# Making one of the one-hots of a table-building loop on ScalarE, and moving 24 gathers to a later stage

## The chip, the cores and the metric

The kernel runs on one core of one Trainium2 chip. The metric is device time in microseconds (us) from the start to the end of one launch. The kernel before takes 3689.09 us, the median of three runs (3686.71 to 3693.25).

## The reference

Four layers of a graph network over 50,000 nodes of 64 features and 25,000 edges `src`, `dst`, with `dst` sorted. Each layer normalizes the rows (and clips them at zero), does its own work over the edges, and adds the result to the rows:

```python
edge_index = jnp.stack([src, dst])
h = jnp.maximum(_layernorm(x, axis=-1), 0.0)
x = x + _L0_gnn_ref(h, edge_index)        # standard deviation over a node's incoming messages
...
x = x + _L1_gnn_ref(h, edge_index, edge_attr_64, ...)   # attention, 5 heads, two layernorms
...
x = x + _L2_gnn_ref(h, src, dst, edge_weight, 50000)    # weighted sum of h[dst] into rows src
...
x = x + _L3_gnn_ref(h, src, dst, L3_gnn_W, L3_gnn_b)    # sum scaled by degrees, matmul, relu
```

Layer 3 needs the number of edges that leave each node; layers 0 to 3 need to know, for each node, whether and where it stands among the destinations. Both are in a table that the stage of this change builds.

## The kernel before

The edges are laid out as 200 tiles of 128 (`NT` = 200, one edge per partition, tile number on the free axis). Only rows that edges touch need the edge work; a node that is nobody's destination depends on its own row alone, and a dense pass over all 50,000 rows computes those. The program is a sequence of stages. Each is a function that opens a block with a part for each engine, and ends with a barrier of all engines, so a stage ends when the last engine's part of it ends. The stages around the change are, in order:

- `setup`: loads indices and weights, transposes the edge columns into the layout above (`srcF`, `dstF`, and the integer forms `srcG`, `dstG`).
- `tables`: builds `TAB`, for each node its out-degree and the place of its row among the destinations. A node number n is split into a high part (125 blocks, padded to 128) and a low part (400 within a block). For each tile of 128 edges VectorE makes five one-hot tiles in f16: two of 400 columns for the low parts of source and destination (L551, in `ohl`), one of 128 columns for the high part of the source (L553, in `ohh` at place 0), and two of 128 for the high part of the destination, weighted by tile number and by partition (L555, L557). TensorE multiplies high by low, three f16 matmuls of 400 columns a tile (L577), and accumulates all 200 tiles in PSUM. Two tiles make a turn's half: VectorE waits on `s_fr` until the buffer half is free (two halves, so it may run one pair of tiles ahead), TensorE waits on `s_oh`. After 100 pairs VectorE copies the sums to `TAB` (L564 to L566) and SyncE stores them to `RT` in DRAM (L521). ScalarE has no part in the stage. GpSimd, beside all this, issues gathers (L480): `XS_EARLY` = 112 of the 200 indirect DMAs that fetch the rows of `x` for the sources of one tile each, and then waits for their landing.
- `dense`: the pass over all nodes, on VectorE, ScalarE, TensorE and SyncE. GpSimd, independently of it, issues 200 gathers `RO<-RT` (out-degree and place, per edge), the other `XS_DENSE` = 88 gathers of `XS`, and `XD_DENSE` = 56 gathers of `XD` (rows of the destinations), all through the helper `gather_tiles` at L480, in this order, and then waits for all their landings.
- a short block of VectorE (`after_gather`, L1109 to L1121) that works out indices from `RO`.
- `first_messages`: layer 0's first pass over `XS`; GpSimd issues 72 more gathers of `XD` beside it. Many further stages follow.

GpSimd's part is unrolled: each gather is its own instruction, in program order. The loops of VectorE and TensorE in `tables` are hardware loops of two pairs of tiles per turn (`TURNS` = 50). No planner is involved; the order is the one written.

In this kernel the wait of TensorE for a pair of tiles is `pe.wait_ge(s_oh, c + 1)`, that of VectorE for a free half is `dve.wait_ge(s_fr, c + 1)`, where `s_fr` starts at 2.

Of the kernel before, what the change touches and what calls it, by code (L numbers as in the profile page):

```python
# [10 lines left out]
def gnn_program(nc, x, src, dst, edge_attr, edge_weight, Wl, bl, Wr, br, We, att, conv_bias,  # L11
# [11 lines left out]
    ALU = mybir.AluOpType  # L23
    ACT = mybir.ActivationFunctionType
# [6 lines left out]
    P = 128  # L31
    G = 8
    NT = 200
# [32 lines left out]
    def sb_in(stack, name, shape, dt=f32):  # L66
        return stack.enter_context(nc.sbuf_tensor(name, shape, dt))

    def ps_in(stack, name, shape, dt=f32):
        return stack.enter_context(nc.psum_tensor(name, shape, dt))  # L70

    def sem(name):
        s = nc.alloc_semaphore(name)
        phase_sems.append(s)
        return s
# [3 lines left out]
    def phase():  # L79

        phase_sems.clear()
        stack = ExitStack()

        def end():
            nc.clear_and_free_semaphores(list(phase_sems))
            nc.all_engine_barrier()  # L86
        stack.callback(end)
        return stack
# [64 lines left out]
    with top:  # L153
# [317 lines left out]
        setup()  # L471


        XS_EARLY, XS_DENSE = 112, 88
        XD_DENSE, XD_FIRST = 56, 128

        def gather_tiles(pool, to, table, index, lo, hi, bound, s):
# [7 lines left out]
        def tables():  # L485
            st = phase()
            with st:
                t = lambda name, shape, dt=f32: sb_in(st, name, shape, dt)
                iN = t("iN", [P, NN], i32); loI = t("loI", [P, NN], f16)
                iH = t("iH", [P, P], i32); hiI = t("hiI", [P, P], f16)  # L490
                iT = t("iT", [P, NT], i32); iP = t("iP", [P, NT], i32)
                room = borrowed(XD)
                tnum = room([P, NT]); pnum = room([P, NT])
                hi32 = t("hi32", [P, NT], i32)
                hi = room([P, 2, NT]); lo = room([P, 2, NT]); tmp = room([P, NT])
                U = 2
                ohl = t("ohl", [P, 2, U, 2, NN], f16)
                ohh = t("ohh", [P, 2, U, 3, P], f16)
                pT = ps_in(st, "pT", [P, 3, 512])
                s_z = sem("tb_zero"); s_y = sem("tb_yzero"); s_rt = sem("tb_rows"); s_xs = sem("tb_xs")  # L500
                s_tab = sem("tb_tab")
                s_i = sem("tb_iota"); s_oh = sem("tb_onehots"); s_fr = sem("tb_free"); s_t = sem("tb_tables")
                TURNS = NT // U // 2
                with nc.Block() as block:
                    @block.gpsimd
                    def _(pool):
                        pool.iota(iN[:, :], [[1, NN]], channel_multiplier=0)
                        pool.iota(iH[:, :], [[1, P]], channel_multiplier=0)
                        pool.iota(iT[:, :], [[1, NT]], base=1, channel_multiplier=0)
                        pool.iota(iP[:, :], [[0, NT]], channel_multiplier=1).then_inc(s_i, 1)  # L510
                        last_row = pool.to_reg(N - 1)
                        gather_tiles(pool, XS, x, srcG, 0, XS_EARLY, last_row, s_xs)
                        pool.wait_ge(s_xs, 16 * XS_EARLY)

                    @block.sync
                    def _(sp):
                        sp.wait_ge(s_z, 1)
                        zeros = M[:, :, :].rearrange("p t d -> p (t d)")[:, 0:2 * D]
                        sp.dma_start(TT[N + NT * P:N + ER].rearrange("(p k) d -> p (k d)", k=2), zeros).then_inc(s_y, 16)
                        sp.wait_ge(s_tab, 1)  # L520
                        sp.dma_start(RT.rearrange("(p n) k -> p n k", p=NP), TAB[0:NP]).then_inc(s_rt, 16)  # L521
                        sp.wait_ge(s_y, 16)
                        sp.wait_ge(s_rt, 16)

                    @block.vector
                    def _(dve):
                        step = Steps(dve, "tb_dve")
                        step(dve.memset(M[:, :, :], 0.0))
                        dve.sem_inc(s_z, 1)
                        dve.wait_ge(s_i, 1)  # L530
                        dve.tensor_copy(loI[:, :], iN[:, :])
                        dve.tensor_copy(hiI[:, :], iH[:, :])
                        dve.tensor_copy(tnum[:, :], iT[:, :])
                        step(dve.tensor_copy(pnum[:, :], iP[:, :]))

                        for k, f in enumerate((srcF, dstF)):
                            step(dve.tensor_scalar(tmp[:, :], f[:, :], (1.0 - NN) / 2, 1.0 / NN, ALU.add, ALU.mult))
                            step(dve.tensor_copy(hi32[:, :], tmp[:, :]))
                            step(dve.tensor_copy(hi[:, k, :], hi32[:, :]))
                            step(dve.tensor_scalar(tmp[:, :], hi[:, k, :], -float(NN), None, ALU.mult))  # L540
                            step(dve.tensor_tensor(lo[:, k, :], tmp[:, :], f[:, :], ALU.add))
                        step(dve.tensor_tensor(tnum[:, :], tnum[:, :], repF[:, :], ALU.mult))
                        step(dve.tensor_tensor(pnum[:, :], pnum[:, :], repF[:, :], ALU.mult))

                        def body(i, u):
                            c = i * 2 + u
                            dve.wait_ge(s_fr, c + 1)
                            for j in range(U):
                                t_ = c * U + j
                                for k in range(2):  # L550
                                    dve.tensor_scalar(ohl[:, u, j, k, :], loI[:, :], lo[:, k, bass.ds(t_, 1)],  # L551
                                                      None, ALU.is_equal)
                                dve.tensor_scalar(ohh[:, u, j, 0, :], hiI[:, :], hi[:, 0, bass.ds(t_, 1)],  # L553
                                                  None, ALU.is_equal)
                                dve.tensor_scalar(ohh[:, u, j, 1, :], hiI[:, :], hi[:, 1, bass.ds(t_, 1)],  # L555
                                                  tnum[:, bass.ds(t_, 1)], ALU.is_equal, ALU.mult)
                                last = dve.tensor_scalar(ohh[:, u, j, 2, :], hiI[:, :], hi[:, 1, bass.ds(t_, 1)],  # L557
                                                         pnum[:, bass.ds(t_, 1)], ALU.is_equal, ALU.mult)
                            last.then_inc(s_oh, 1)
                        with dve.Fori(0, TURNS) as i:  # L560
                            body(i, 0)
                            body(i, 1)
                        dve.wait_ge(s_t, 1)
                        dve.tensor_copy(TAB[:, :, 1], pT[:, 0, 0:NN])  # L564
                        step(dve.tensor_scalar(TAB[:, :, 0], pT[:, 2, 0:NN], float(NT), None, ALU.mult))
                        step(dve.tensor_tensor(TAB[:, :, 0], TAB[:, :, 0], pT[:, 1, 0:NN], ALU.add))  # L566
                        dve.sem_inc(s_tab, 1)

                    @block.tensor
                    def _(pe):  # L570
                        pe.sem_inc(s_fr, 2)
                        def body(i, u, first=False, stop=False):
                            c = i * 2 + u
                            pe.wait_ge(s_oh, c + 1)
                            for j in range(U):
                                for n, (a, b) in enumerate(((0, 0), (1, 1), (2, 1))):
                                    last = pe.matmul(pT[:, n, 0:NN], ohh[:, u, j, a, :], ohl[:, u, j, b, :],  # L577
                                                     start=first and j == 0, stop=stop and j == U - 1)
                            last.then_inc(s_fr, 1)
                            return last  # L580
                        body(0, 0, first=True)
                        body(0, 1)
                        with pe.Fori(1, TURNS - 1) as i:
                            body(i, 0)
                            body(i, 1)
                        body(TURNS - 1, 0)
                        body(TURNS - 1, 1, stop=True)
                        pe.wait_ge(s_fr, 2 * TURNS + 2)
                        pe.sem_inc(s_t, 1)

        tables()
        tab_st.close()

# [1869 lines left out]
```

## Time and profile before

| what | value |
|---|---|
| median of three runs | 3689.09 us (3686.71 to 3693.25) |
| the profiled execution, its own time | 3703.07 us |
| its span, first to last instruction | 3701.4 us |
| busy: PE / DVE / ACT / POOL | 2176.4 / 2457.1 / 876.0 / 2081.9 us |
| granted TensorE clock over the span | 0.773 |
| stage `tables`, first gather to first gather of `dense` | 47.11 to 294.42 us |
| stage `dense`, first gather to the block behind it | 294.42 to 791.04 us |

PE is TensorE, PEld its weight load, DVE VectorE, ACT ScalarE, POOL GpSimd, SP SyncE. Busy time is a sum over instructions; instructions of one engine can overlap in the record, so the distance between starts, not the duration, says what one costs in a stream. "issue" behind a bracket is time in which the engine waited for nothing that the profile shows. A name such as `XD` can stand for a tile that borrows its room (the index columns `hi`, `lo`, `tnum` and `pnum` of `tables` lie in `XD`, the work tiles of `dense` in `M`).

### The profile page before, as it was taken

Reading aid. Unit: us, or ns where it says so; the run is one execution under the profiler, and the core shown is the slowest. Engines: PE = TensorE matmul, PEld = TensorE weight load, DVE = VectorE, ACT = ScalarE, POOL = GpSimd, SP = SyncE. Lnnn points to the kernel's source line nnn. Section 1 sums busy time; section 2 is a strip of 40 time slices with the busy share of each in tenths; the row PEclk is TensorE's granted clock in tenths of the full one; section 3 lists DMA queues with packets and bytes.
Section 4 is the critical chain, followed back from the end, with each engine's and each line's share of the span. In section 5 each row is a group of like instructions: output and inputs, shape, how many; then the busy total and the mean of one; then the engine's idle time right before and its main releaser. Section 6 shows DMA issues by size and latency. Waiting matters only on the chain. (4 is left out here: it accounts for less than half of the span.)

```text
span 3701.4 us, 51227 instructions
## 1 busy us (share of the span) xinstructions
PE 2176.4 (59%) x12923; PEld 1607.5 (43%) x12923; DVE 2457.1 (66%) x5026; ACT 876.0 (24%) x2257; POOL 2081.9 (56%) x1847
## 2 busy tenths in 40 slices
PE   2667777824854349888840788677544440113874
PEld 1224555513544336666630678555444440112553
DVE  7997888847857629999953898599643333443321
ACT  0003444401100025555520344333111110000000
POOL 4866777766700017777720556211377776773776
PEclk9999999955975569999975899889655555555887
DMA  1002222311445521111111000122233333433221
GB/s 26 17 13 55 56 56 71 79 28 33 126 111 180 160 50 31 31 31 31 30 40 1 35 0 1 49 77 77 57 49 44 43 38 70 112 111 86 93 91 55
DMA packets 161633, 216.83 MB, mean 59 GB/s; under 512 B 88245, under 2 KB 103289, under 8 KB 161314
## 3 DMA queue, kind: packets, MB, share of 16 engines
q1 hardware_dynamic: 83342, 168.39, 15.0%
q0 software_dynamic: 68544, 33.77, 7.5%
q10 hardware_dynamic: 9684, 13.97, 1.0%
q8 instruction: 22, 0.36, 0.0%
q14 instruction: 41, 0.34, 0.0%
HBM read 164.63 MB, written 57.42 MB: 60 GB/s over the span
## 5 line engine op out<-in xcount | busy, mean ns | idle before, releaser
L1613 POOL DMA_INDIRECT XS<-T,riI x200 | 230.1, 1150 | 324.4 <-issue 317.3
L2218 POOL DMA_INDIRECT TT<-l2a_R,idY x200 | 329.0, 1645 | 131.4 <-ACT l2a_R L2205 57.9
L1945 POOL TENSOR_TENSOR l1e_Gd<-XS,LG 128x320 f32 (+1 forms) x200 | 171.2, 877 | 273.7 <-POOLq L1937 165.7
L480 POOL DMA_INDIRECT XS<-in_x_dram,srcG x200 | 271.4, 1357 | 65.9 <-issue 65.9
L480 POOL DMA_INDIRECT RO<-RT,srcG x200 | 220.8, 1104 | 104.7 <-issue 64.9
L480 POOL DMA_INDIRECT XD<-in_x_dram,dstG x200 | 221.5, 1108 | 91.3 <-issue 63.2
L2263 POOL DMA_INDIRECT XS<-TT,gI x200 | 226.1, 1131 | 72.5 <-issue 61.8
L2436 POOL DMA_INDIRECT out_dram<-l3c_R,dstS x200 | 207.4, 1037 | 88.2 <-issue 62.1
L2185 PE MATMUL l2a_pS<-l2a_R,l2a_S 128*128 128x64 f32 x400 | 136.1, 444 | 151.0 <-ACT l2a_R L2205 151.0
L1629 POOL TENSOR_TENSOR l1c_Y<-l1c_Y,attB 128x320 f32<-128x320 f32 x200 | 163.2, 816 | 94.6 <-ACT l1c_Y L1672 93.1
L908 PE MATMUL l3a_en_ps<-M,l3a_en_sfl 128*2 (+1 forms) x400 | 46.6, 309 | 287.7 <-DVEq L2285 287.7
L612 PE MATMUL dn_blank<-ones 128*128 128x512 bf16 x798 | 203.0, 387 | 9.1 <-PEq L86 9.1
L577 PE MATMUL pT<-ohl,ohh 128*128 128x400 f16 x600 | 134.3, 366 | 114.8 <-DVE ohh L557 114.5
L1983 PE MATMUL l1e_pC<-WlS,l1e_GT 128*128 128x64 f32 x1200 | 162.8, 273 | 24.6 <-ACT l1e_GT L2001 24.6
L2185 PEld LDWEIGHTS l2a_pS<-l2a_R,l2a_S 128*128 128x128 f32 x400 | 101.0, 313 | 169.5 <-ACT l2a_R L2205 160.0
L1528 DVE TENSOR_REDUCE LG<-l1c_Y 128x650 f32 (+1 forms) x200 | 164.3, 821 | 4.7 <-POOL l1c_Y L1629 2.2
L908 PEld LDWEIGHTS l3a_en_ps<-M,l3a_en_sfl 128*2 128x2 f32 x400 | 38.3, 118 | 295.9 <-issue 294.6
L1983 PEld LDWEIGHTS l1e_pC<-WlS,l1e_GT 128*128 128x128 f32 x1200 | 152.4, 195 | 33.1 <-ACT l1e_GT L2001 30.6
L2180 PE MATMUL l2a_pS<-l2a_m,l2a_S 128*128 128x64 f32 x400 | 123.0, 424 | 70.4 <-DVEq L2168 70.4
L1923 DVE TENSOR_TENSOR l1e_G<-M,LG 128x320 f32 (+1 forms) x200 | 149.9, 789 | 21.7 <-PE l1e_pC L1983 20.7
L2083 POOL TENSOR_TENSOR XS<-XD,cD 128x512 f32<-128x512 f32 x25 | 31.6, 1264 | 225.5 <-DVEq L801 218.8
L1034 PE MATMUL l0e_s_ps<-M,l0e_s_S 128*128 (+1 forms) x400 | 91.6, 424 | 105.9 <-DVE l0e_s_S L1025 105.9
(449 smaller groups left out, 6321.8 us busy)
## 6 DMA issues: line engine op xcount, KB each, us to landing
l0e_S<-srcP SPq DMA_DIRECT2D x25, 576.0 KB
l0c_s_S<-dstP SPq DMA_DIRECT2D x25, 512.0 KB
l0e_s_S<-dstP SPq DMA_DIRECT2D x25, 512.0 KB
l1c_S<-dstP SPq DMA_DIRECT2D x50, 256.0 KB
l1g_S<-dstP SPq DMA_DIRECT2D x25, 512.0 KB, 3.3
l2a_S<-srcP SPq DMA_DIRECT2D x25, 512.0 KB
l3c_s_S<-dstP SPq DMA_DIRECT2D x25, 512.0 KB
M<-in_x_dram SPq DMA_DIRECT2D x25, 448.0 KB
```

The costliest lines, as they stand in the source:

```text
L480: pool.indirect_dma_start(out=to[:, t_, :], out_offset=None, in_=table, in_offset=bass.IndirectOffsetOnAxis(ap=index[:, t_:t_ + 1], axis=0 ...
L612: pe.matmul(to[:, :], ones3[:, :], ones3[:, :].unsqueeze(1).broadcast_to([P, 4, P]), start=True, stop=True)
L1528: eng.tensor_reduce(LG[:, :, bass.ds(m, 1), :].rearrange("p k a h -> p k (a h)"), Y[:, j % 2], AX.X, ALU.add).then_inc(s_red, 1)
L1613: pool.indirect_dma_start(out=XS[:, t_, :], out_offset=None, in_=T1, in_offset=bass.IndirectOffsetOnAxis(ap=riI[:, t_:t_ + 1], axis=0), bo ...
L1629: pool.tensor_tensor(y, y, by_head(attB[:, :]), ALU.mult).then_inc(s_yp, 1)
L1923: last = eng.tensor_tensor(Gs[:, hf % 2, j, 0:H, :], M[:, bass.ds(t_, 1), 0:D].broadcast_to([P, H, D]), LG[:, 0, bass.ds(t_, 1), :].rearra ...
L1945: last = eng.tensor_tensor(Gd[:, hf % 2, j, :, :], XS[:, bass.ds(t_, 1), :].broadcast_to([P, H, D]), LG[:, 1, bass.ds(t_, 1), :].rearrange ...
L1983: last = eng.matmul(pC[:, j * D:(j + 1) * D], GT[:, j % 2, f, :], WlS[:, f, :], start=f == 0, stop=f == 2)
L2185: return eng.matmul(pS[:, j % 4, 0:D], S1[:, u, j, :], of, start=False, stop=True)\
L2218: pool.indirect_dma_start(out=TT, out_offset=bass.IndirectOffsetOnAxis(ap=idY[:, t_:t_ + 1], axis=0), in_=R[:, c % 2, j, :], in_offset=Non ...
L2263: pool.indirect_dma_start(out=XS[:, t_, :], out_offset=None, in_=TT, in_offset=bass.IndirectOffsetOnAxis(ap=gI[:, t_:t_ + 1], axis=0), bou ...
L2436: pool.indirect_dma_start(out=out, out_offset=bass.IndirectOffsetOnAxis(ap=dstS[:, t_:t_ + 1], axis=0), in_=R[:, c % 2, j, :], in_offset=N ...
```

## The change

ScalarE gets a part in `tables`. For each tile it computes `away = (column - high part of the source)^2` (Square, the negated high part as a per-partition bias, 128 columns, f32), and for each pair of tiles `relu(1 - away)` (Relu over 256 columns, f16), which is 1 where the column equals the high part and 0 elsewhere; this fills `ohh` at place 0. VectorE's L553 goes. VectorE makes `minus` (the negated high parts) and `unit` (ones) once ahead of its loop and signals `s_hi`. ScalarE waits on `s_fr` as VectorE does, on its own `s_away` between Square and Relu, and signals `s_ohs`; TensorE waits on `s_ohs` besides `s_oh`. And 24 gathers of `XS` move from `tables` to `dense`.

```diff
-        XS_EARLY, XS_DENSE = 112, 88
+        XS_EARLY, XS_DENSE = 88, 112
         XD_DENSE, XD_FIRST = 56, 128
@@ tables
+                away = t("away", [P, 2, U, P])
+                minus = room([P, NT]); unit = t("unit", [P, 1])
@@ vector, ahead of the loop
+                        dve.memset(unit[:, :], 1.0)
+                        step(dve.tensor_scalar(minus[:, :], hi[:, 0, :], -1.0, None, ALU.mult))
+                        dve.sem_inc(s_hi, 1)
@@ vector, in the loop, per tile
-                                dve.tensor_scalar(ohh[:, u, j, 0, :], hiI[:, :], hi[:, 0, bass.ds(t_, 1)],
-                                                  None, ALU.is_equal)
@@ a new part of the block
+                    @block.scalar
+                    def _(act):
+                        act.wait_ge(s_hi, 1)
+                        def body(i, u):
+                            c = i * 2 + u
+                            act.wait_ge(s_fr, c + 1)
+                            for j in range(U):
+                                act.activation(away[:, u, j, :], hiI[:, :], ACT.Square,
+                                               bias=minus[:, bass.ds(c * U + j, 1)]).then_inc(s_away, 1)
+                            act.wait_ge(s_away, c * U + U)
+                            act.activation(ohh[:, u, :, 0, :], away[:, u], ACT.Relu, bias=unit[:, 0:1], scale=-1.0)\
+                                .then_inc(s_ohs, 1)
+                        with act.Fori(0, TURNS) as i:
+                            body(i, 0)
+                            body(i, 1)
@@ tensor
                             pe.wait_ge(s_oh, c + 1)
+                            pe.wait_ge(s_ohs, c + 1)
```

## Rows read from the trace of the kernel before

**Rows 1.** Windows over two stretches of the stage `dense`: length, busy time of each engine, clock, DMA
```profile
294.00:746.00 452.00, 361.78 (x2098) 236.74 (x2096) 392.47 (x750) 195.53 (x402) 346.85 (x314) 0.96 0.27 64
746.00:788.00 42.00, 0.00 (x0) 0.00 (x0) 0.00 (x0) 0.00 (x0) 29.88 (x31) 0.55 0.14 36
```

**Rows 2.** Timeline, end of `dense`: start, duration, engine, operation, idle before
```profile
777.51 1.00 POOL L480 DMA_INDIRECT XD<-in_x_dram,dstG  x1 [0.30 <-issue]
781.74 0.99 POOL L480 DMA_INDIRECT XD<-in_x_dram,dstG  x1 [3.23 <-issue]
...
786.94 1.01 POOL L480 DMA_INDIRECT XD<-in_x_dram,dstG  x1 [0.30 <-issue]
791.04 0.26 DVE L1109 TENSOR_SCALAR RC<-RO 128x200 f32<-128x200 f32 x1 [45.30 <-PEq L86]
```

**Rows 3.** Timeline of GpSimd, last two gathers of `tables`, first of `dense`
```profile
250.71 1.85 POOL L480 DMA_INDIRECT XS<-in_x_dram,srcG  x1 [0.30 <-issue]
252.86 1.85 POOL L480 DMA_INDIRECT XS<-in_x_dram,srcG  x1 [0.30 <-issue]
294.42 0.99 POOL L480 DMA_INDIRECT RO<-RT,srcG  x1 [39.71 <-POOLq L86]
```

**Rows 4.** Timeline, end of `tables`: issue of the store of the table
```profile
286.55 0.28 SPq L521 DMA_DIRECT2D RT<-TAB  x1
```

**Rows 5.** One line each: count, duration min/median/max, first and last start
```profile
L557 DVE TENSOR_SCALAR ohh<-hiI,XD x200: 300/309/566, 65.7 to 283.1; 128x128 f16<-128x128 f16 x100
```

**Rows 6.** Timeline, two tiles of the steady `tables` loop
```profile
100.05 0.55 DVE L551 TENSOR_SCALAR ohl<-loI,XD 128x400 f16<-128x400 f16 x2
...
100.19 1.19 PE L577 MATMUL pT<-ohl,ohh 128*128 128x400 f16 x6 [0.96 <-DVE ohh L557]
100.52 0.25 DVE L553 TENSOR_SCALAR ohh<-hiI,XD 128x128 f16<-128x128 f16 x1
100.68 0.31 DVE L555 TENSOR_SCALAR ohh<-hiI,XD 128x128 f16<-128x128 f16 x1
100.90 0.31 DVE L557 TENSOR_SCALAR ohh<-hiI,XD 128x128 f16<-128x128 f16 x1
...
102.20 0.55 DVE L551 TENSOR_SCALAR ohl<-loI,XD 128x400 f16<-128x400 f16 x2
```

**Rows 7.** Costliest groups of `tables`: count, busy, mean ns, idle before
```profile
L480 POOL DMA_INDIRECT XS<-in_x_dram,srcG x112 | 173.8, 1552 | 34.0 <-issue 34.0
...
L553 DVE TENSOR_SCALAR ohh<-hiI,XD 128x128 f16<-128x128 f16 x200 | 50.7, 253 | 0.0
```

**Rows 8.** Timeline, a slow stretch of TensorE in `tables`
```profile
121.85 3.93 PE L577 MATMUL pT<-ohl,ohh 128*128 128x400 f16 x12 [0.96 <-DVE ohh L557]
...
123.62 0.32 DVE L557 TENSOR_SCALAR ohh<-hiI,XD 128x128 f16<-128x128 f16 x1
...
124.21 0.56 DVE L551 TENSOR_SCALAR ohl<-loI,XD 128x400 f16<-128x400 f16 x2 [0.27 <-PE pT L577]
```

**Rows 9.** Waits of GpSimd in `dense`: total, times, longest
```profile
POOL RO L480 <- issue: 64.9, 199, 4.6
...
POOL XS L480 <- issue: 31.9, 88, 5.3
POOL XD L480 <- issue: 20.6, 58, 3.2
```

**Rows 10.** Groups of ScalarE over the whole span: count, busy, mean ns, idle before
```profile
L1672 ACT ACTIVATE l1c_Y<-l1c_pY 128x320 f32<-128x320 f32 x200 | 85.8, 429 | 45.8 <-PE l1c_pY L1587 44.3
...
L737 ACT ACTIVATE dn_s<-dn_s,eps 125x8 f32<-125x8 f32 x150 | 45.1, 301 | 32.6 <-DVE dn_s L779 15.0 <-DVE dn_s L782 14.3 <-DVE dn_s L776 3.2
...
L741 ACT ACTIVATE M<-M 125x512 f32<-125x512 f32 x50 | 31.4, 628 | 50.3 <-DVE M L773 50.3
...
L915 ACT ACTIVATE l0a_en_sfl<-SFL 128x16 f32 (+1 forms) x25 | 5.0, 199 | 53.2 <-PEq L86 53.2
...
L737 ACT ACT_TABLE_LOAD x2 | 2.6, 1283 | 0.0
```

More of the change, by code:

```diff
@@ L501, in tables @@
                 s_tab = sem("tb_tab")
-                s_i = sem("tb_iota"); s_oh = sem("tb_onehots"); s_fr = sem("tb_free"); s_t = sem("tb_tables")
+                s_i = sem("tb_iota"); s_oh = sem("tb_onehots"); s_hi = sem("tb_high"); s_away = sem("tb_away"); s_ohs = sem("tb_srchigh"); s_fr = sem("tb_free"); s_t = sem("tb_tables")
                 TURNS = NT // U // 2
```

## The prediction

> **What bounds the kernel now.** I read the windows over the stage `dense` first, as it receives the 24 gathers. VectorE, TensorE and ScalarE work up to about 746 us, and in the 42 us from 746 to 788 none of them is busy: only GpSimd is, with 31 gathers [rows 1]. The timeline of that tail shows one gather every 1.30 us (781.74 to 786.94 is four of them), one pause, and the next stage at 791.04 [rows 2]. So the end of `dense` is set by GpSimd's count of gathers, with 42 us to spare for everybody else.
>
> Then the stage `tables`. GpSimd's last gather there starts at 252.86 us; the next one, the first of `dense`, at 294.42, after 39.71 us of idling [rows 3]. The table is stored at 286.55 [rows 4], right behind the loop of VectorE, whose last one-hot starts at 283.1 [rows 5]. So `tables` is set by VectorE, and GpSimd idles at its end. Two tiles of that loop take 102.20 − 100.05 = 2.15 us, TensorE's six matmuls on them 1.19 us with 0.96 us of waiting for VectorE ahead of them [rows 6]. Before the change, then, the stage ends with VectorE and the one behind it with GpSimd, and the two edits act on just these two ends.
>
> **Edit 1, the one-hot leaves VectorE.** The duration of L553 is 253 ns, 50.7 us for 200 [rows 7], but durations overlap in a stream. By starts, L553 holds the engine from 100.52 to 100.68, 0.16 us, against 0.22 us for the step of its neighbour L555 (100.68 to 100.90) and 0.47 us for the two L551 (100.05 to 100.52) [rows 6]. From tile to tile that step is 0.16 or 0.17, and I take 0.163. That is 200 x 0.163 = **32.6 us**, and a pair of tiles goes from 2.15 to 1.82 us. The bounds are 0, if another engine sets the pace at 2.15, and the 50.7 us of busy time.
>
> Three things eat into it. Ahead of the loop VectorE gets a memset and one small tensor_scalar: about **0.4 us**, in line with its steps of 0.3 to 0.4 us there (a 128x200 operation).
>
> TensorE has slow bursts. From 121.85 us twelve matmuls took 3.93 us, where two bursts of 1.19 are usual, and VectorE, due at 123.62 + 0.22 = 123.84, came only at 124.21: 0.37 us lost [rows 8]. I count nine such stretches of two bursts in the stage, some 24 us apart, and the loop's total says the same: 217.4 us between the first and the last L557 [rows 5] is 199 steps of 1.092 against 1.075 in the steady state, 3.4 us lost, 0.38 each. A slow burst needs nearly 2.0 us per pair of tiles. That fits in 2.15 but not in 1.82, so each of its two bursts can cost up to 0.33 us that was slack so far: 0 to 0.66 per stretch. For eight stretches in the shorter stage that is 0 to 5.3 us; I take 0.44 each, as the second burst can partly hide behind the half-buffer of lead: **3.5 us**. The ninth stretch falls away with the shorter stage, 0.4 us back.
>
> ScalarE must keep under 1.82 us a pair. The nearest rows: 301 ns for an operation of 8 columns with a pointer bias, 199 ns for 16 columns without one, 628 ns for a Square of 512 columns without one [rows 10]. The last two give (628 − 199) / 496 = 0.865 ns a column. Two Squares of 128 columns with bias are 2 x (301 + 120 x 0.865) = 0.81 us, the Relu of 256 columns 301 + 248 x 0.865 = 0.52 us, together 1.33 us; with up to 0.1 us for each of three hand-offs (`s_fr`, `s_away`, `s_ohs`) 1.6 us. It starts when TensorE frees the half, about 1.4 us (the burst of 1.19 and the hand-offs) after VectorE finished that earlier pair, and has until 2 x 1.82 = 3.64 us after it: 1.4 + 1.6 = 3.0, so it is in time with 0.6 us to spare. What hides it is VectorE's four remaining one-hots; if that cover is gone it costs (see the third rival). The Trainium skill (ScalarE: Activation LUTs, Rules for kernel authors) speaks against this edit: relu and arithmetic belong on VectorE. Its figures (same page, What ACT_TABLE_LOAD costs) make the three instructions 2 x 387 + 493 = 1267 ns ahead of any overlap, an estimate close to the 1.33 us from the rows; by them too the slower engine is the right one as long as it is idle, and here it is.
>
> The table load is 1.28 us, once, at the stage's head or in `dense` behind a wait for DMA: nothing. TensorE's second wait is in line behind the first. SyncE's queue gets nothing new. GpSimd's gathers in `tables` average 1552 + 304 ns [rows 7]; where VectorE is steady they start every 2.15 us, once in two of its tiles (250.71, 252.86) [rows 3]; 88 of them, 13 at 1.30 ahead of the loop and 75 at no more than 2.15, end near 225 us, ahead of the new end of the loop at some 254. Hidden.
>
> Edit 1 gives 32.6 − 0.4 − 3.5 + 0.4 = **29.1 us**.
>
> **Edit 2, 24 gathers more in `dense`.** They leave a place where they were hidden: all 112 end at 252.86 + 1.85 = 254.7 us [rows 3], and the shorter loop would end at about 254. In `dense` VectorE's work keeps its length, and GpSimd fits 314 gathers beside its 452 us [rows 1]. What comes on top lands in the tail at 1.30 us [rows 2]: 24 x 1.30 = **31.2 us**. Were they to cost what one costs beside VectorE, 452 / 314 = 1.44, it would be 34.6; that is the upper bound, and the tail price the lower. The 200 `RO` gathers stay ahead of them and the 56 `XD` behind; each DMA is only issued there, and nobody but the barrier waits for any of them. Their DMA time is no limit: in the tail the queues are 14% busy.
>
> Then the pauses. GpSimd's gathers show three pauses in `dense` with no releaser, of 4.6, 5.3 and 3.2 us [rows 9]; the third is in rows 2. Counting the gathers of the timeline from the first on, they stand behind the 225th, the 338th and the 451st: every 113. One such step earlier is behind the 112th, and that is the last gather of `tables` [rows 3], so the pause there is covered by the 39.71 us of idling. With only 88 gathers in `tables`, the 112th is the 24th of `dense`, where GpSimd has no idle time, and the pause is seen. Its price, the mean of the three less the usual 0.30: (4.6 + 5.3 + 3.2) / 3 − 0.3 = 4.1 us, between 2.9 and 5.0. I take **4.1**. The Trainium skill (Runtime: NRT & Kernel Launch, Instruction fetch mechanics) says that an engine's instructions are refilled in blocks of 256, and that this is hidden by the rate of issue. By that rule there would be no pause to pay, and the sum would be 4.1 lower. The regular step of 113 gathers agrees with refilling in blocks, but the three pauses are not hidden.
>
> **Sum.** 31.2 + 4.1 − 29.1 = **+6.2 us**. All after `dense` starts from the same barrier with the same work. Against the profiled execution that is 3703.1 + 6.2 = 3709.3; it was 14.0 us above the median of the runs, so against the median 3689.1 + 6.2 = **3695.3 us**. The three runs spread over 0.18%, so 0.2% (7.4 us) is about what a measurement of this kernel can tell from no change.
>
> **Rivals.**
> - *No fourth pause.* It stays hidden, or the refill falls on the barrier again. Then +6.2 − 4.1 = +2.1, and with no added loss in TensorE's slow bursts −1.4: 3688 to 3691 us. For it: the page's rule, and that the first pause was never seen. Against it: the steps of 113.
> - *VectorE gains by duration.* 50.7 instead of 32.6 us: 6.2 − 18.1 = −11.9, 3677 us. Starts speak against it.
> - *ScalarE becomes the bound of `tables`.* One mechanism with a threshold: its two Squares, Relu and waits must take over 1.82 us a pair. At 2.0 us the loop gives back 100 x 0.18 = 18 us: 3713; at 2.15 there is nothing left of edit 1: +35, 3724 us. For it: three instructions in a chain, pointer biases read through registers, a hand-off to itself. Against it: 1.33 to 1.6 us from the rows.
> - *TensorE stays slow.* If its slow bursts, 2.0 us a pair, took up the whole loop: 3713 to 3724 as well. Against it: over 150 of 200 tiles run at 1.19 a pair now.
> - *A table load at each function.* Square and Relu in different sets would be two loads of 1283 ns a pair [rows 10], ScalarE at 3.9 us a pair, the stage 170 to 200 us longer: near 3880. Against it: the later stage with Square, Sqrt and the Relu at L1672 runs 200 Relus, and no group of loads is listed at its lines, only the two at L737 [rows 10].
>
> **How the numbers follow.** The forecast case 0.53, no fourth pause 0.20, gain by duration 0.06, ScalarE 0.10, TensorE 0.08, table loads 0.03. The forecast's own range is +1 to +12: 2.9 to 5.0 for the pause, 31.2 to 34.6 for the gathers, 0 to 5.3 for the slow bursts; about three tenths of it lies beyond +7.4. Faster by over 0.2%: 0.06 and a little of the second case, 0.08. Slower: 0.21 from the last three and 0.16 of the first, 0.37. Same: 0.55. The range 3683 to 3713 leaves out the gain by duration and the upper part of the last three cases, under 0.2.
>
> **What would show it.** Edit 1: starts of two L551 groups of neighbouring tiles 0.91 us apart, first gather of `dense` near 265 instead of 294.42; ScalarE's Relu ending ahead of VectorE's L557-to-be; TensorE's waits still on VectorE. Edit 2: 55 to 58 gathers in the tail of `dense` instead of 31, the next block near 797, and a fourth pause near the 24th gather of `dense`. I would be wrong if the first gather of `dense` came much later than 265 (then see who TensorE waits for), if there were no pause after the 112th gather, or if the tail's gathers were not 1.30 us apart.

## The result and the profile after

| kernel | median, us | ratio to before in the same call | 95% interval |
|---|---|---|---|
| before | 3689.09 (3686.71 to 3693.25, 5 runs) | | |
| changed | 3705.69 (3702.10 to 3711.96, 5 runs) | 1.0045 | 1.0030 to 1.0059 |
| changed, once more | 3706.79, before 3691.22 | 1.0039 | 1.0025 to 1.0053 |

The change is slower, by 16.6 us in the first comparison and 15.6 us in the second (medians). By the forecast's own measure, 0.2%, that is slower and not "the same". The kernel before has medians from 3689 to 3700 us in different measurements, so each kernel is compared with the runs of before that were taken together with it. The profiled execution of the changed kernel took 3702.1 us, span 3700.3.

The windows of the changed kernel over `dense` (to the end of VectorE's work, and from there to the end of the gathers) and over the loop of `tables`; columns as in [rows 1]:

```profile
273.00:726.00 453.00, 360.73 (x2098) 236.46 (x2098) 391.85 (x750) 194.44 (x401) 349.29 (x319) 0.97 0.26 65
726.00:793.00 67.00, 0.00 (x0) 0.00 (x0) 0.17 (x1) 0.00 (x0) 49.10 (x50) 0.53 0.12 32
64.00:265.00 201.00, 119.95 (x600) 51.39 (x600) 192.42 (x802) 178.87 (x350) 77.83 (x75) 1.00 0.06 12
```

The tail in which only GpSimd works, behind the end of the others' work, has grown from 42 us and 31 gathers [rows 1] to 67 us and 50 gathers. In `tables` the granted clock of TensorE is 1.00, its upper level: the slow bursts of [rows 8] are gone.

Its timeline at the seams, GpSimd's last gather of `tables` and first of `dense`:

```profile
163.22 1.33 POOL L480 DMA_INDIRECT XS<-in_x_dram,srcG  x1 [0.30 <-issue]
274.11 0.99 POOL L480 DMA_INDIRECT RO<-RT,srcG  x1 [109.56 <-POOLq L86]
```

and the last gather of `dense`, with the first instruction of the block behind it:

```profile
792.12 1.01 POOL L480 DMA_INDIRECT XD<-in_x_dram,dstG  x1 [0.30 <-issue]
...
798.08 0.27 DVE L1129 TENSOR_SCALAR RC<-RO 128x200 f32<-128x200 f32 x1 [71.91 <-PEq L86]
```

`dense` begins at 274.11 instead of 294.42 [rows 3], 20.3 us earlier, where the forecast had 29.1. The block behind it begins at 798.08 instead of 791.04 [rows 2], 7.0 us later. That looks near the forecast, but it is a sum of other terms, and this profile of before had two long pauses of GpSimd in `dense`; between the second profiles of the two kernels it is 12.6 us (barriers at 786.7 and 799.3). The groups of `tables` show the first of these terms (count, busy us, mean ns, idle before):

```profile
L480 POOL DMA_INDIRECT XS<-in_x_dram,srcG x88 | 91.0, 1034 | 26.7 <-issue 26.7
L579 ACT ACTIVATE away<-hiI,XD 128x128 f32<-128x128 f16 x200 | 68.6, 390 | 0.6
...
L579 ACT ACT_TABLE_LOAD x50 | 64.2, 1283 | 81.0 <-DVEq L546 64.3 <-PE pT L597 16.7
...
L582 ACT ACTIVATE ohh<-away,unit 128x256 f16<-128x256 f32 x100 | 50.8, 508 | 3.2
```

There are 50 table loads, one in each turn of ScalarE's loop. And the gathers take 1034 ns, not the 1552 of [rows 7]: they no longer keep to VectorE's pace. One turn of the loop, two pairs of tiles:

```profile
256.10 1.28 ACT L579 ACT_TABLE_LOAD   x1 [0.32 <-PE pT L597]
256.16 0.56 DVE L556 TENSOR_SCALAR ohl<-loI,XD 128x400 f16<-128x400 f16 x2 [0.23 <-PE pT L597]
...
257.39 0.69 ACT L579 ACTIVATE away<-hiI,XD 128x128 f32<-128x128 f16 x2
...
258.12 0.51 ACT L582 ACTIVATE ohh<-away,unit 128x256 f16<-128x256 f32 x1
...
258.77 2.37 PE L597 MATMUL pT<-ohl,ohh 128*128 128x400 f16 x12 [1.59 <-ACT ohh L582]
...
259.24 0.51 ACT L582 ACTIVATE ohh<-away,unit 128x256 f16<-128x256 f32 x1
...
260.06 1.28 ACT L579 ACT_TABLE_LOAD   x1 [0.32 <-PE pT L597]
```

The turn takes 260.06 − 256.10 = 3.96 us, 1.98 a pair. ScalarE waits for a free half, loads the table, then makes its one-hots; TensorE waits for ScalarE (1.59 us), and VectorE for TensorE (0.23). The turn is a chain of two engines: the load, the Squares and the Relu of the first pair end at 258.12 + 0.51 = 258.63, TensorE's matmuls on that pair start at 258.77 and take 1.19 us [rows 6], to 259.96, and with the half that they free ScalarE begins its next turn at 260.06. ScalarE itself idles only 0.32 us a turn. VectorE's own eight one-hots of a pair take 1.83 where nothing holds them up, as an experiment below shows.

### The profile page after: what moved, and what is told of

It reads as the page before. It is cut to its first block and busy times, and to the rows that moved or that the text cites. A ratio compares the mean times of both kernels' runs of the same rounds, so it can differ in the third digit from the quotient of the medians.

```text
span 3700.3 us, 51780 instructions
## 1 busy us (share of the span) xinstructions
PE 2164.5 (58%) x12923; PEld 1606.2 (43%) x12923; DVE 2425.4 (66%) x4828; ACT 1051.8 (28%) x2606; POOL 2018.4 (55%) x1847
## 5 line engine op out<-in xcount | busy, mean ns | idle before, releaser
L2456 POOL DMA_INDIRECT out_dram<-l3c_R,dstS x200 | 205.6, 1028 | 88.2 <-issue 62.1
L480 POOL DMA_INDIRECT XS<-in_x_dram,srcG x200 | 216.1, 1081 | 63.7 <-issue 63.7
L597 PE MATMUL pT<-ohl,ohh 128*128 128x400 f16 x600 | 120.1, 337 | 109.5 <-ACT ohh L582 72.3
```

Of the source, the lines that this page charges most:

```text
L480: pool.indirect_dma_start(out=to[:, t_, :], out_offset=None, in_=table, in_offset=bass.IndirectOffsetOnAxis(ap=index[:, t_:t_ + 1], axis=0 ...
L2456: pool.indirect_dma_start(out=out, out_offset=bass.IndirectOffsetOnAxis(ap=dstS[:, t_:t_ + 1], axis=0), in_=R[:, c % 2, j, :], in_offset=N ...
```

## The experiments

The lengths below are from barrier to barrier, in us, in the one profiled execution of each kernel. `weighted` is a stage of layer 1, long behind `dense`. "Branch idle" is ScalarE's idle time there between two of its instructions around the turn of its loop, summed over the stage; the branch back to the loop's head lies in it. It is shown further down.

| kernel | `tables` | `dense` | `weighted` | branch idle | median (before) | ratio, interval |
|---|---|---|---|---|---|---|
| before | 248.0 | 497.2 | 290.1 | 7.4 | 3689.09 | |
| before again | 249.6 | 491.7 | 287.9 | 7.4 | 3700.01 (3699.91) | 0.9996, 0.9985 to 1.0006 |
| changed | 227.8 | 524.6 | 291.9 | 9.4 | 3705.69 (3689.09) | 1.0045, 1.0030 to 1.0059 |
| changed again | 228.7 | 524.8 | 296.0 | 9.4 | 3706.79 (3691.22) | 1.0039, 1.0025 to 1.0053 |
| edit 1 alone | 228.3 | 492.4 | 296.0 | 9.4 | 3686.11 (3699.91) | 0.9963, 0.9950 to 0.9976 |
| edit 2 alone | 248.2 | 531.5 | 287.8 | 7.4 | 3731.27 (3699.91) | 1.0082, 1.0066 to 1.0098 |
| load ahead of the loop | 213.2 | 523.4 | 296.0 | 8.3 | 3701.94 (3699.91) | 1.0007, 0.9996 to 1.0018 |
| before, ScalarE code added | 248.5 | 493.9 | 292.9 | 8.3 | 3695.26 (3691.22) | 1.0009, 1.0001 to 1.0018 |
| 148 gathers early | 228.8 | 461.1 | 291.5 | 9.4 | 3638.50 (3691.22) | 0.9856, 0.9841 to 0.9870 |
| the same, 32 copies ahead | 251.5 | 458.3 | 293.0 | 8.1 | 3662.91 (3691.22) | 0.9918, 0.9905 to 0.9931 |
| the same, 64 increments ahead | 227.9 | 458.1 | 289.7 | 7.5 | 3635.61 (3690.00) | 0.9854, 0.9836 to 0.9872 |
| the same, 128 increments ahead | 227.7 | 459.8 | 295.8 | 9.6 | 3645.20 (3690.00) | 0.9880, 0.9863 to 0.9898 |

**The kernel before again.** No edit.

> The kernel before, unchanged, for a second profiled execution of it. Theory (the profiled execution of before was slow in its later stages): the stages up to dense agree with the first profile within 1 us, those behind it are 5 to 15 us shorter in sum, and the time is that of before, 3689. Rival (the change slows something behind dense): the later stages are as long as in the first profile.

The profiled execution of before (3703.07 us) lay 14 us above its median, so spans can't be subtracted without care. The second one, itself 5 us above its median, isn't what I had expected: `dense` is 5.5 us shorter and not within 1 us, and the stages behind it are 6 us longer in sum and not 5 to 15 shorter, one late stage alone by 6. The longer stages of one kernel scatter by 1 to 6 us between executions; `tables` and the stage ahead of it by no more than 1.6.

**Edit 1 alone.**

```diff
-        XS_EARLY, XS_DENSE = 88, 112      # of the changed kernel
+        XS_EARLY, XS_DENSE = 112, 88
```

> Edit 1 alone: the one-hot on ScalarE with its table load in each turn, 112 gathers kept in tables. Theory (ScalarE with its load of 1.28 us a turn sets the loop at 3.97 us a turn, and the gathers no longer hang on VectorE's pace): tables ends 20 us earlier, its 112 gathers end near 200 us, dense is as long as before; 17 to 22 us faster than before. Rival (the change slows something behind dense by some 10 us): only about 10 us faster. Rival (112 gathers now set the end of tables): tables ends near 256 us of gathers, as before less 27.

13.8 us faster than before, between the two expectations: `tables` is 20 us shorter and `dense` as before, as the theory has it, and then some 7 us are lost further on, in `weighted`. The gathers in `tables`:

```profile
L480 POOL DMA_INDIRECT XS<-in_x_dram,srcG x112 | 115.7, 1033 | 34.0 <-issue 34.0
```

The last of the 112 starts at 195.4 us, far ahead of the loop's end at 264, so there was no need to move any.

**Edit 2 alone.**

```diff
-        XS_EARLY, XS_DENSE = 112, 88      # of the kernel before
+        XS_EARLY, XS_DENSE = 88, 112
```

> Edit 2 alone: 24 gathers moved to dense, VectorE makes all one-hots. Theory (each of the 24 costs 1.30 us in the tail of dense, and the pauses are counted from the stage's own first gather, so no fourth one is seen): dense 27 to 32 us longer, tables the same, 27 to 32 us slower, pauses behind the 113th, 226th and 339th gather of dense. Rival (pauses counted over the whole program, as the prediction had it): a pause behind the 24th gather of dense, and 35 us slower.

31.4 us slower. The tail behind the others' work, and GpSimd's waits in `dense` (total, times, longest):

```profile
746.00:820.00 74.00, 0.01 (x1) 0.00 (x0) 0.74 (x2) 0.00 (x0) 54.44 (x55) 0.53 0.14 32
...
POOL RO L480 <- issue: 64.9, 199, 4.6
...
POOL XS L480 <- issue: 39.1, 112, 5.3
POOL XD L480 <- issue: 20.1, 56, 3.4
```

There are 55 gathers in the tail, 24 more than before. The `RO` row is the one of before to the digit [rows 9]; the row of `XS` has grown by 24 waits of 0.30 us and nothing else. So there is no fourth pause. In the traces the pauses of `dense` stand behind the 113th, 226th and 339th gather of the stage in every kernel that has so many there (with 308 gathers behind the first two): the count begins with the stage. The changed kernel's first one shows the same (the 113th gather of its `dense` at 430.13):

```profile
430.13 0.99 POOL L480 DMA_INDIRECT RO<-RT,srcG  x1 [0.30 <-issue]
434.23 1.00 POOL L480 DMA_INDIRECT RO<-RT,srcG  x1 [3.10 <-issue]
```

It was a coincidence of the kernel before that `tables` had 112. The pauses' own lengths vary, 3.1 to 5.3 us of idling, and make up most of the scatter of `dense`: 13.2 us in the first profile of before and 9.9 in the second, of 5.5 us between them.

**The table loaded ahead of the loop.**

```diff
                         act.wait_ge(s_hi, 1)
+                        act.activation(warm[:, 0:1], unit[:, 0:1], ACT.Square)
+                        act.activation(warm[:, 1:2], unit[:, 0:1], ACT.Relu)
```

> The changed kernel with one Square and one Relu of one column each ahead of ScalarE's loop, so that the table is loaded once and not in each turn. Theory (the load is what held the loop at 1.98 us a pair): the loop takes 1.83 to 1.9 us a pair, tables ends 7 to 15 us earlier than in the changed kernel, and the time is 7 to 15 us under its 3705.7. Rival (ScalarE's chain of Square, wait and Relu holds the loop even without the load): no more than 2 us earlier.

The loads in the loop are gone, and `tables` is 213.2 us, 14.6 to 15.5 shorter than in the two profiles of the changed kernel. The kernel is 2.0 us slower than before, which its interval can't tell from no change, where the changed kernel is 16 to 17 slower. The one load, two of its groups in `tables` (count, busy us, mean ns, idle before), and the one-hot that comes last in each tile (duration min/median/max, first and last start), which is L557 in the kernel before [rows 5]:

```profile
45.66 1.28 ACT L575 ACT_TABLE_LOAD   x1 [45.66 <-PEq L86]
...
L480 POOL DMA_INDIRECT XS<-in_x_dram,srcG x88 | 120.7, 1372 | 26.7 <-issue 26.7
...
L581 ACT ACTIVATE away<-hiI,XD 128x128 f32<-128x128 f16 x200 | 69.3, 393 | 60.7 <-PE pT L599 60.7
...
L560 DVE TENSOR_SCALAR ohh<-hiI,XD x200: 296/299/541, 66.0 to 249.1; 128x128 f16<-128x128 f16 x100
```

A pair of tiles in its timeline:

```profile
150.36 0.69 ACT L581 ACTIVATE away<-hiI,XD 128x128 f32<-128x128 f16 x2 [0.59 <-PE pT L599]
...
151.09 0.51 ACT L584 ACTIVATE ohh<-away,unit 128x256 f16<-128x256 f32 x1
...
152.19 0.69 ACT L581 ACTIVATE away<-hiI,XD 128x128 f32<-128x128 f16 x2 [0.59 <-PE pT L599]
...
152.60 1.52 POOL L480 DMA_INDIRECT XS<-in_x_dram,srcG  x1 [0.30 <-issue]
```

ScalarE idles 0.59 us a pair and the pair takes 1.83, VectorE's pace. The gathers are slow again, 1.52 us and one in two tiles, as before with its 1.85 [rows 3]. So it isn't L553 that held them up; they are slow in the kernels whose VectorE stream runs without a gap, and fast in those where it waits once a turn.

**The changed kernel again.** No edit. Expected before it ran: `tables` 20 to 22 us shorter, `dense` 27 to 33 longer, `weighted` 2 to 8 longer and 14 to 19 us slower in all, against 7 to 11 if the length of `weighted` had been chance. It was 15.6 us slower, with `weighted` at 296.0 us. The first profile of the same kernel had 291.9, so that stage scatters by 4 us with nothing changed.

**The kernel before with added ScalarE code.** The losses in `weighted` called for a test with nothing else of the change:

```diff
+                    @block.scalar
+                    def _(act):
+                        for n in range(18):
+                            act.activation(pad[:, n:n + 1], ones[:, 0:1], ACT.Copy)
```

> The kernel before, with nothing of the change but a part for ScalarE in tables: 18 copies of one column, which it runs while it is idle, about as many instructions as the change adds to ScalarE's stream. Nobody waits for them. Theory (added instructions ahead move ScalarE's later loops in its program, and the loop in weighted then pays at its branch): that branch takes about 0.23 us, weighted takes 292 to 296 us and not 288 to 290, tables and dense stay, and it is 4 to 8 us slower than before. Rival (weighted is slower for something that the change leaves behind in data, waits or the clock): branch 0.16, weighted at 288 to 290, the same time as before.

The row is that of a small ScalarE operation right behind the turn of its loop in `weighted`; its idle time behind `M`, the last number, is what to read. In the kernel before:

```profile
L915 ACT ACTIVATE l1e_en_sfl<-SFL 128x16 f32 (+1 forms) x25 | 5.4, 216 | 79.6 <-PEq L86 72.0 <-ACT M L2006 7.4
```

In the changed kernel:

```profile
L935 ACT ACTIVATE l1e_en_sfl<-SFL 128x16 f32 (+1 forms) x25 | 5.4, 216 | 82.2 <-PEq L86 72.7 <-ACT M L2026 9.4
```

And in this one:

```profile
L921 ACT ACTIVATE l1e_en_sfl<-SFL 128x16 f32 (+1 forms) x25 | 5.4, 216 | 80.9 <-PEq L86 72.5 <-ACT M L2012 8.3
```

18 copies in `tables` that nobody waits for lengthen that idle time from 7.4 to 8.3 us; in the records the time from ScalarE's branch to its next instruction is 0.23 us and not 0.16. `weighted` takes 292.9 us in this one profile, where the three profiles with the old ScalarE code have 287.8 to 290.1. The kernel is 4.0 us slower by medians, at the lower end of what I had expected; the interval, 0.4 to 6.6 us, leaves out zero, narrowly.

**More gathers early.** As the gathers run at 1.34 us beside the changed loop, and `dense` ends with GpSimd:

```diff
-        XS_EARLY, XS_DENSE = 88, 112      # of the changed kernel
+        XS_EARLY, XS_DENSE = 148, 52
```

> The changed kernel with 148 gathers of XS in tables and 52 in dense. Theory (with ScalarE in the loop the gathers start every 1.34 us, so 148 end near 249 us, ahead of the loop's end at 264; in dense 308 gathers then end with VectorE's work, whose end sets the stage): tables 228 us, dense 457 to 464 us, 45 to 58 us faster than before. Rival (more gathers bring back the slow pace of one in 2 us and hold tables up): tables 30 us longer or more, under 30 us faster than before.

52.7 us faster than before. The windows over the loop of `tables`, over the gathers of `dense`, and from the last gather to the end of VectorE's work:

```profile
64.00:265.00 201.00, 120.84 (x595) 51.66 (x596) 196.63 (x802) 178.83 (x350) 139.01 (x135) 1.00 0.11 22
274.00:709.00 435.00, 348.83 (x1989) 229.88 (x1989) 374.33 (x717) 185.83 (x384) 334.44 (x308) 0.95 0.26 65
709.00:731.00 22.00, 18.75 (x111) 11.60 (x109) 18.19 (x34) 8.35 (x17) 1.15 (x1) 1.00 0.09 27
```

135 gathers fit beside the loop without lengthening the stage (228.8 us, against 227.8 and 228.7 with 75 beside it), and the tail is turned round: now VectorE works on for 22 us after GpSimd's last gather. How much of the 52.7 us needs edit 1 wasn't run: with 112 gathers early it gave 13.8, and no kernel had more than 112 early and all one-hots on VectorE.

With 148 gathers `tables` has a pause too, behind its own 113th:

```profile
195.07 1.00 POOL L480 DMA_INDIRECT XS<-in_x_dram,srcG  x1 [0.30 <-issue]
199.30 1.00 POOL L480 DMA_INDIRECT XS<-in_x_dram,srcG  x1 [3.23 <-issue]
```

**The same with 32 copies ahead of the loop.**

```diff
+                        for n in range(32):
+                            act.activation(pad[:, n:n + 1], ones[:, 0:1], ACT.Copy)
                         act.wait_ge(s_hi, 1)
```

> As g1_more_early, with 32 copies of one column more ahead of ScalarE's loop, which it runs while it waits for the high parts. Theory (they move its later loops on in the program): the branch in weighted is back at 0.16 us, the stage at 288 to 290 us, and it is 2 to 8 us faster than g1_more_early. Rival: no difference in weighted.

A miss, and an instructive one. The copies need a table too, so it is loaded ahead, VectorE's stream closes up, and the gathers slow down:

```profile
L480 POOL DMA_INDIRECT XS<-in_x_dram,srcG x148 | 197.0, 1331 | 48.0 <-issue 48.0
```

Without the copies the same 148 took 1028 ns each. Now the last starts at 290.7 us and they set the end of `tables`: 251.5 us in place of 228.8, and 24 us slower in all. `weighted` wasn't helped at this position: 293.0 us, the branch at 0.23.

**64 and 128 semaphore increments instead,** which load no table:

```diff
+                        for n in range(64):                 # 128 in the other kernel
+                            act.sem_inc(s_pad, 1)
                         act.wait_ge(s_hi, 1)
```

> As g1_more_early, with 64 semaphore increments on ScalarE ahead of its loop in tables; they load no table, so the loop keeps its load and the gathers their pace. Theory (where ScalarE's loop of the stage weighted stands in its program decides what the branch costs, and some positions are free): its branch is back at 0.16 us for this or for 128, weighted at 288 to 290 us, and the kernel 2 to 6 us faster than g1_more_early at its 3638.5; tables and dense as in g1. Rival (the position has no part in it): branch 0.23 to 0.26 with both.

> As g3_pad64, with 128 increments. Same theories: branch at 0.16 us and weighted at 288 to 290 us for at least one of the two, or 0.23 to 0.26 for both.

The row of `weighted` with 64:

```profile
L937 ACT ACTIVATE l1e_en_sfl<-SFL 128x16 f32 (+1 forms) x25 | 5.4, 216 | 80.3 <-PEq L86 72.7 <-ACT M L2028 7.5
```

And with 128:

```profile
L937 ACT ACTIVATE l1e_en_sfl<-SFL 128x16 f32 (+1 forms) x25 | 5.4, 216 | 81.0 <-PEq L86 71.3 <-ACT M L2028 9.6
```

The same loop, the same work, 0.16 and 0.25 us from the branch to the next instruction, 6 us apart in `weighted`, and 3635.6 against 3645.2 us in time (3634.8 to 3638.2 and 3642.5 to 3650.4, 4 runs each). With 64 the kernel is the fastest of the study, 1.46% under before (interval 1.28 to 1.64); against the one without increments it can't be told apart by ratio (0.9854 and 0.9856).

## Why the prediction missed, and where it held

The forecast was 3695.3 us, +6.2, as the likeliest and "no change" with a chance of 0.55; measured were +16.6 and +15.6. The range to 3713 held it, the most probable case didn't come about. That the range held is partly luck, as large errors of both signs cancel: the loads cost 15.1 us and `weighted` 6.4 that were not forecast; the absent fourth pause gives 4.1 back, edit 1 without its loads 6.3 more than forecast, and a stage of layer 0 1.5. These make +9.6, and 6.2 + 9.6 = 15.8. By its steps:

- **What sets the ends of the two stages: held for the kernel before.** VectorE `tables`, GpSimd `dense`. Each edit alone moved just the end that was named: edit 1 alone −20 and ±0, edit 2 alone ±0 and +34 (497.2 to 531.5).
- **0.163 us for L553, from starts and not from durations: held.** With the load out of the loop a pair takes 1.83 us, against 2.15: 0.16 a tile.
- **"The table load is 1.28 us, once": this step failed.** It came in each turn of the loop, 50 times. The rival with loads at each function had weighed two loads a pair and was dismissed with a stage in which none is repeated. But there the table had been loaded long before: the trace of the kernel before has four loads, the two at L737 and one each at L741 and L1782, at 293.7, 300.7, 1894.9 and 2368.2 us, none of them in a repeated turn. All its other ScalarE loops have their first turns written out ahead of the loop; the new one has not, and its first function, the first of the whole program that needs a table, stands inside it. ScalarE's three operations themselves cost 1.2 us a pair (0.69 and 0.51) where 1.33 was worked out. With the load the pace is set by ScalarE and TensorE in turn, at 1.98 us a pair, near the third rival's 2.0; but that rival's condition, Squares, Relu and waits over 1.82 us, was not met. Shown: without the loads `tables` is 15 us shorter.
- **3.5 us lost in TensorE's slow bursts: wrong in sign.** The granted clock was 1.00 through the loop in the changed kernel and in the others with edit 1 (0.99 in one), where it was 0.93 in the kernel before. With the load ahead the loop takes 249.1 − 66.0 = 183.1 us from the first to the last of these one-hots, against 217.4 [rows 5]: 34.3 us less. At 1.83 a pair the faster tiles make 32.3 of it, and the 3.4 us that the loop of before loses have shrunk to 1.4, all of it in the first turns. `tables` as a whole is 248.6 − 213.2 = 35.4 us shorter, with 248.6 the mean of the four profiles without edit 1, where 29.1 was forecast. Why the clock no longer fell isn't settled.
- **24 gathers at 1.30 us in the tail: held,** 50 and 55 gathers there in place of 31 (47 in place of 23 in the second profiles), 1.30 apart but for a pause. `dense` grew by 34.3 us where the pauses were alike (edit 2 alone against the first profile), and by 30 from the mean of before's two profiles to that of the changed kernel's two. 1.0 of the 34.3 us is VectorE's own work ending later, 31.4 the tail, 1.9 the time from the last gather's start to the barrier (3.9 and 5.8 us).
- **The fourth pause, 4.1 us: wrong.** The step of 113 was read rightly and its origin wrongly: it is the stage. Nor do the traces bear out that these are refills of instructions, as the prediction took them. The Trainium skill (Runtime: NRT & Kernel Launch, Instruction fetch mechanics) says that a taken branch out of the window forces a fetch of its target; a stage is entered by a branch, and a count that restarts there would fit. But the DMA records have the packets of the two queues that bring instructions, 22 of 16 KB and some 40 of up to 8 KB in a profile, and none of them lies within 9 us of any of the pauses in `tables` and `dense`, in any of the twelve profiles. What GpSimd does in them stays open. Two late stages with 200 gathers, one instruction each, have a single such pause behind their 113th, of 1.3 to 2.4 us.
- **"All after `dense` starts from the same barrier with the same work": wrong by some 5 us.** `weighted` took 288.6 us in the mean of three profiles whose ScalarE code is that of before, and 295.0 in four with edit 1 (291.9, 296.0 and 296.0 with the loads in the loop, 296.0 with the load ahead). One stage of layer 0 became 1.5 us shorter (200.0 to 198.5) in all kernels with edit 1 and in none without; what does that isn't settled.

The sum in measured terms: `tables` −20.3, `dense` +30 to +34, `weighted` +6.4, the stage of layer 0 −1.5, together +15 to +19, around the two measured differences. All other stages sum to 2464 us in the mean of four profiles without edit 1 and to 2463 in four with it, but to anything from 2455 to 2474 in a single one, which is why two single profiles can't be compared by their totals.

In `weighted` the branch itself costs 0.08 us more in each of some ten turns, 0.8 us in all. Where the idle sum is 9.4 us a second step of 0.08 us stands between the semaphore and the branch, so that place in the program accounts for 1 to 2 us. The rest goes with TensorE's clock in the stage: 0.98 granted where it took 288 us, 0.96 or 0.97 from 290 to 293, 0.94 at 296. That longer turns and a lower clock come together is seen in the profiles; that the one brings the other wasn't shown, and the changed kernel had 0.96 and 0.94 in its two profiles with the same branches.

## What to carry to other kernels

Before putting a function on an idle engine inside a hardware loop, look where its table load will stand: if the first function that needs the table is inside the loop, run one small operation ahead of it. A transfer queue that sets the end of a stage wants its work moved to where it is hidden, and whether it is hidden depends on the pace beside the neighbour as it will be: here 36 more gathers early made the kernel faster and 24 fewer made it slower. And a program that is changed on one engine moves that engine's later loops; a few us in a far stage can come from there, and a kernel with only idle padding can tell.

## What the runs showed of the hardware

- GpSimd's gathers beside VectorE's f16 one-hots started once in two of VectorE's tiles in the kernels where that stream has no gaps (2.15 us a gather at 1.075 a tile, 1.83 at 0.91), and 1.34 to 1.37 us apart in the mean in those where VectorE waits once a turn. The slower loop (228 us) thus hid more gathers than the faster one (148 against an estimated 114, from (249 − 64) / 1.83 + 13).
- Pauses of 3.1 to 5.3 us behind each 113th gather of `tables` and `dense`, counted from the stage's first.
- A table load in a loop's turn took 1283 ns and came again in each of 50 turns; with one small Square and Relu ahead of the loop it came once.
- A loop's branch on ScalarE took 0.16 or 0.23 to 0.25 us depending on what stands ahead in its program: 0.16 in the kernel before and with 64 increments, 0.23 with 18 or 32 copies and with the change, 0.25 with 128 increments.
